# Two batches fewer gathered from x in the lead-in, and counts moved between the layers of a graph network kernel

### Which function is being tuned?

```python
def conv(x, W1, W2, src, dst, n_nodes):
    ones = jnp.ones(src.shape[0], dtype=x.dtype)
    deg_out = jnp.clip(segment_sum(ones, src, n_nodes), 1.0)
    deg_in = jnp.clip(segment_sum(ones, dst, n_nodes), 1.0)
    norm = jax.lax.rsqrt(deg_out[src] * deg_in[dst])
    h_src, h_dst = x[src], x[dst]
    msg = (h_src @ W1 + h_src * h_dst @ W2) * norm[:, None]
    return x @ W1 + segment_sum(msg, dst, n_nodes)
h = relu(conv(x, W1_1, W2_1, src, dst, n))
h = conv(h, W1_2, W2_2, src, dst, n)
out = layernorm(x + h)          # over the 64 features
```

### What was edited?

Six batches instead of eight are gathered from x in the lead-in; the ring of layer zero stays at eight, so batches six and seven are gathered from the table by the layer itself, with their norms in the rows. One batch of norms instead of two is looked up at the end of the lead-in and five, instead of six, in layer zero, in its first five steps. Layer zero counts at every other step from 8 to 44 (19 batches, not 12), layer one at three of four steps up to 41 (32 batches, not 39). The turning of lanes and the picks of the lead-in are written as loops for any `AHEAD`.

```diff
@@ -63,11 +63,12 @@
 NORM_TILES = [(a, b) for a, b in zip([0] + NORM_END, NORM_END)]
 
 
-EARLY = 8
-EARLY_FRAMES = {0: (0, 6), 1: (6, EARLY)}
-assert all(8 * b <= FRAME_TILE[f + 1] + FRAME_SHIFT[f + 1] - BACK for f, (_, b) in EARLY_FRAMES.items())
-
-AHEAD = 2
+EARLY = 6
+EARLY_FRAME = 0
+assert 8 * EARLY <= FRAME_TILE[EARLY_FRAME + 1] + FRAME_SHIFT[EARLY_FRAME + 1] - BACK
+
+AHEAD = 1
+BEGUN = EARLY
 
 X_FIRST = 308
 X_LOADS = [(a, a + 44) for a in range(0, X_FIRST, 44)] + [(a, a + 41) for a in range(X_FIRST, FULL_TILES, 41)]
...
@@ -253,13 +254,10 @@
                 last = G.iota(k.place[:, i:i + n], pattern=[[1, n]], base=1, channel_multiplier=0, **free)
             last.then_inc(consts, 1)
             pool.wait_ge(extremes_made, 2)
-            for f, (b0, b1) in enumerate(EARLY_FRAMES.values()):
-                pool.wait_ge(rows_known, f + 1)
-                for b in range(b0, b1):
-                    for i in range(8):
-                        c = 8 * b + i
-                        G.indirect_dma_start(out=k.rows[:, b, i, 0:D], out_offset=None, in_=x,
-                                             in_offset=bass.IndirectOffsetOnAxis(ap=k.row_i[:, c:c + 1], axis=0)).then_inc(k.gathered[b], 16)
+            pool.wait_ge(rows_known, 1)
+            for c in range(8 * EARLY):
+                G.indirect_dma_start(out=k.rows[:, c // 8, c % 8, 0:D], out_offset=None, in_=x,
+                                     in_offset=bass.IndirectOffsetOnAxis(ap=k.row_i[:, c:c + 1], axis=0)).then_inc(k.gathered[c // 8], 16)
 
         @block.tensor
         def _(pe):
...
@@ -317,18 +315,28 @@
                 for n, f in enumerate(NORM_FRAMES[:-2]):
                     if i == LAST_PIECE[f] + 1:
                         differ(n)
+            differ(5)
+            differ(6)
+
+            def turn_lanes(b):
+                pe.wait_ge(k.lanes_hot, b + 1)
+                if b >= 2:
+                    pe.wait_ge(k.lanes_back, b - 1)
+                for i in range(8):
+                    last = nc.tensor.transpose(half(4 + b % 2)[:, i * P:(i + 1) * P], lane_hot[b % 2][:, :, i], ident16[:, :])
+                last.then_inc(k.lanes_turned, 1)
+            pe.wait_ge(deg_made, len(NORM_TILES))
+            for b in range(min(2, AHEAD)):
+                turn_lanes(b)
             for b in range(AHEAD):
-                pe.wait_ge(k.lanes_hot, b + 1)
+                pe.wait_ge(k.lanes_back, b + 1)
                 for i in range(8):
-                    last = nc.tensor.transpose(half(4 + b)[:, i * P:(i + 1) * P], lane_hot[b][:, :, i], ident16[:, :])
-                last.then_inc(k.lanes_turned, 1)
-                differ(5 + b)
-            pe.wait_ge(deg_made, len(NORM_TILES))
-            for c in range(8 * AHEAD):
-                pe.wait_ge(k.lanes_back, c // 8 + 1)
-                if c >= 2:
-                    pe.wait_ge(k.degree_picked, c - 1)
-                nc.tensor.matmul(bank[2 + c % 2][:, 0:TILES], lane_hot_t[c // 8][:, :, c % 8], k.deg[:, :], start=True, stop=True).then_inc(k.degree_met, 1)
+                    c = 8 * b + i
+                    if c >= 2:
+                        pe.wait_ge(k.degree_picked, c - 1)
+                    nc.tensor.matmul(bank[2 + c % 2][:, 0:TILES], lane_hot_t[b % 2][:, :, i], k.deg[:, :], start=True, stop=True).then_inc(k.degree_met, 1)
+                if b + 2 < AHEAD:
+                    turn_lanes(b + 2)
 
         @block.scalar
         def _(act):
...
@@ -367,19 +375,19 @@
             def lanes_over(b):
                 act.wait_ge(k.lanes_turned, b + 1)
                 act.wait_ge(piece_placed, 12)
-                A(lane_hot_t[b], half(4 + b)[:, 0:8 * P].rearrange("p (i l) -> p l i", i=8), ACT.Copy).then_inc(k.lanes_back, 1)
+                if b >= 2:
+                    act.wait_ge(k.degree_met, 8 * (b - 1))
+                A(lane_hot_t[b % 2], half(4 + b % 2)[:, 0:8 * P].rearrange("p (i l) -> p l i", i=8), ACT.Copy).then_inc(k.lanes_back, 1)
             for n, (a, b) in enumerate(NORM_TILES):
                 act.wait_ge(added, NORM_FRAMES[n] + 1)
                 A(k.number16[:, a + 1:b + 1], node_grid[:, BACK + a:BACK + b], ACT.Copy).then_inc(number16_made, 1)
-                if n == 5:
-                    lanes_over(0)
-                if n == 6:
-                    lanes_over(1)
                 act.wait_ge(deg_made, n + 1)
                 A(root[:, a:b], k.deg[:, a:b], ACT.Sqrt).then_inc(root_made, 1)
                 if n == 0:
-                    act.wait_ge(rows_known, len(EARLY_FRAMES))
+                    act.wait_ge(rows_known, 1)
                     A(lane16[:, :], k.grid[:, 1, BACK:BACK + 8 * EARLY], ACT.Copy).then_inc(lanes_read, 1)
+            for b in range(AHEAD):
+                lanes_over(b)
             act.wait_ge(k.found, 1)
             A(root_up[:, :], k.degree[:, 0:8 * AHEAD], ACT.Sqrt).then_inc(k.root_found, 1)
 
...
@@ -558,16 +569,18 @@
             norms(4)
             add(7)
             add(8)
+            degrees(5)
             lane_hots(0)
-            lane_hots(1)
-            degrees(5)
             degrees(6)
             norms(5)
             norms(6)
             dve.wait_ge(norm_made, len(NORM_TILES))
             row_numbers(8 * EARLY, CHUNKS)
-            for c in range(8 * AHEAD):
-                pick(c)
+            for b in range(AHEAD):
+                if b + 1 < AHEAD:
+                    lane_hots(b + 1)
+                for c in range(8 * b, 8 * b + 8):
+                    pick(c)
             early_norms()
 
 
...
@@ -578,12 +591,12 @@
 GROUP = [(t, t + 8) for t in range(0, TILES - 8, 8)] + [(TILES - 8, TILES - 4), (TILES - 4, TILES)]
 GROUPS = len(GROUP)
 GN = 8
-RINGS = (EARLY, 4)
+RINGS = (8, 4)
 BANKS = 3
 
 
-COUNT_AT = [{s: (s - 9) // 3 for s in range(9, 44, 3)}, {}]
-COUNT_AT[1] = {s: len(COUNT_AT[0]) + i for i, s in enumerate(s for s in range(45) if s not in (7, 14, 21, 28, 35, 42))}
+COUNT_AT = [{s: (s - 8) // 2 for s in range(8, 45, 2)}, {}]
+COUNT_AT[1] = {s: len(COUNT_AT[0]) + i for i, s in enumerate(s for s in range(42) if s % 4 != 3)}
 COUNTS = [[COUNT_AT[l][s] for s in sorted(COUNT_AT[l])] for l in range(2)]
 
 
...
@@ -768,7 +781,7 @@
 
         @block.gpsimd
         def _(pool):
-            for b in range((EARLY, 0)[l], BATCHES):
+            for b in range((BEGUN, 0)[l], BATCHES):
                 done(pool, rows_scaled if l == 0 else summed, b - RING + 1)
                 for i in range(BATCH[b]):
                     c = FIRST[b] + i
...
@@ -1040,7 +1053,7 @@
 
             def norm_of(b):
                 r, q, d = root_up[:, :], square_up[:, :], k.degree[:, 8 * b:8 * b + 8]
-                dve.wait_ge(k.root_found, b)
+                dve.wait_ge(k.root_found, b - AHEAD + 2)
                 step(V.reciprocal(r, r))
                 step(V.scalar_tensor_tensor(q, r, -0.5, r, ALU.mult, ALU.mult))
                 step(V.tensor_tensor(q, q, d, ALU.mult))
...
@@ -1649,7 +1663,7 @@
             k = Kept(keep, ctx, weights)
             with ExitStack() as first:
 
-                k.rows = keep("rows", [P, EARLY, 8, ROW], F32, first)
+                k.rows = keep("rows", [P, RINGS[0], 8, ROW], F32, first)
 
                 k.degree, k.ident16 = keep("degree", [P, 8 * EARLY], F32, first), keep("ident16", [P, P], F16, first)
 
```

More of the change, by code:

```diff
@@ L143, in prepare @@
         lane16 = sb("lane16", [P, 8 * EARLY], F16)
-        lane_hot = [hot[1][:, :, 40 + 8 * j:48 + 8 * j] for j in range(AHEAD)]
-        lane_hot_t = [hot[2][:, :, 40 + 8 * j:48 + 8 * j] for j in range(AHEAD)]
+        lane_hot = [hot[1][:, :, 40 + 8 * j:48 + 8 * j] for j in range(2)]
+        lane_hot_t = [hot[2][:, :, 40 + 8 * j:48 + 8 * j] for j in range(2)]
         picks = spreads_of[:, :, :, :, :].rearrange("p j a w r -> p (j a w r)").rearrange("p (n t) -> p n t", t=TILES)
@@ L497, in lane_hots @@
                 dve.wait_ge(lanes_read, 1)
-                V.tensor_tensor(lane_hot[b], k.lanes8[:, :, :], lane16[:, 8 * b:8 * b + 8].unsqueeze(1).to_broadcast([P, P, 8]), ALU.is_equal).then_inc(k.lanes_hot, 1)
+                if b >= 2:
+                    dve.wait_ge(k.lanes_turned, b - 1)
+                V.tensor_tensor(lane_hot[b % 2], k.lanes8[:, :, :], lane16[:, 8 * b:8 * b + 8].unsqueeze(1).to_broadcast([P, P, 8]), ALU.is_equal).then_inc(k.lanes_hot, 1)
             def pick(c):
                 dve.wait_ge(k.degree_met, c + 1)
-                V.scalar_tensor_tensor(picks[:, c], k.place[:, 0:TILES], k.grid[:, 0, BACK + c:BACK + c + 1], bank[2 + c % 2][:, 0:TILES],
+                if c >= 16:
+                    dve.wait_ge(k.degree_picked, c - 15)
+                V.scalar_tensor_tensor(picks[:, c % 16], k.place[:, 0:TILES], k.grid[:, 0, BACK + c:BACK + c + 1], bank[2 + c % 2][:, 0:TILES],
                                        ALU.is_equal, ALU.mult, accum_out=k.degree[:, c:c + 1]).then_inc(k.degree_picked, 1)
@@ L536, in _ @@
                 add(f - 1)
-                if f - 1 in EARLY_FRAMES:
```

(9 more changed lines are left out.)

### What did one profiled run look like?

How to read it: one execution, slowest core, us unless ns; L and a number is a source line. 1 busy time by engine, 2 the same in 40 slices (tenths; PEclk the granted TensorE clock), 3 DMA queues, 4 the chain that set the end, 5 groups by cost and what they waited for, 6 DMA issues and landing times. The chain is left out here.

```text
span 1738.5 us, 33540 instructions
## 1 busy us (share of the span) xinstructions
PE 1026.9 (59%) x13068; PEld 904.0 (52%) x13068; DVE 1012.6 (58%) x2423; ACT 754.3 (43%) x2768; POOL 832.5 (48%) x819
## 2 busy tenths in 40 slices
PE   2661566465655655665567336666666666666666
PEld 2640355454644544555467326565655555555565
DVE  8992556355544553554558525566565666666556
ACT  3000133354444553544559303444444445545445
POOL 5885432455354454444530465555554555555540
PEclk9999985666666665666779667677676777777777
DMA  9761101111111111111111312232433333232222
GB/s 211 198 237 21 17 13 29 36 47 45 32 46 34 42 47 36 42 35 43 46 41 48 84 32 41 64 63 64 82 63 64 64 65 65 64 62 61 60 61 51
DMA packets 148701, 106.59 MB, mean 61 GB/s; under 512 B 115832, under 2 KB 128568, under 8 KB 147900
## 3 DMA queue, kind: packets, MB, share of 16 engines
q1 hardware_dynamic: 122856, 71.17, 15.2%
q0 software_dynamic: 25472, 32.83, 10.9%
q10 hardware_dynamic: 212, 0.42, 0.1%
HBM read 59.24 MB, written 45.11 MB: 60 GB/s over the span
## 5 line engine op out<-in xcount | busy, mean ns | idle before, releaser
L775 POOL DMA_INDIRECT c_rows<-table,k_row_i x398 | 386.0, 970 | 409.0 <-PE c_sum L808 227.5
L775 POOL DMA_INDIRECT k_rows<-table,k_row_i x334 | 330.4, 989 | 410.3 <-DVE c_yr L1065 319.7
L808 PE MATMUL c_sum<-c_rows,c_sel 128*128 128x64 bf16 x4665 | 263.2, 221 | 268.7 <-issue 247.2
L899 ACT ACTIVATE c_uvt<-c_turn 128x512 f32<-128x512 f32 x196 | 106.6, 596 | 644.2 <-PE c_turn L840 502.9
L808 PEld LDWEIGHTS c_sum<-c_rows,c_sel 128*128 128x128 bf16 x4665 | 227.8, 118 | 302.9 <-issue 298.8
L1104 DVE TENSOR_TENSOR c_sum<-c_sum,c_own 128x512 f32<-128x512 f32 x94 | 65.6, 698 | 426.4 <-PE c_sum L808 333.9
L833 PE MATMUL c_out<-k_wcat,c_uvt 128*128 128x64 f32 x1504 | 227.7, 315 | 137.4 <-ACT c_uvt L899 112.5
L833 PEld LDWEIGHTS c_out<-k_wcat,c_uvt 128*128 128x128 f32 x1504 | 215.1, 227 | 159.3 <-ACT c_uvt L899 128.3
L808 PE MATMUL c_sum<-c_yr,c_sel 128*128 128x64 bf16 x1555 | 225.4, 223 | 50.8 <-issue 42.1
L1055 DVE TENSOR_SCALAR c_sel<-k_place,k_grid 128x512 bf16<-128x512 f16 (+2 forms) x796 | 232.1, 357 | 39.0 <-PE c_sum L808 39.0
L808 PE MATMUL c_sum<-c_rest,c_sel 128*128 128x64 bf16 x1555 | 223.7, 222 | 48.4 <-issue 48.3
(11 more groups left out here) (203 smaller groups left out, 1323.8 us busy)
## 6 DMA issues: line engine op xcount, KB each, us to landing
table<-c_y SPq DMA_DIRECT2D x48, 384.0 KB
out<-c_y SPq DMA_DIRECT2D x48, 256.0 KB
c_res<-in_x SPq DMA_DIRECT2D x46, 256.0 KB
c_rows<-table,k_row_i POOLq DMA_INDIRECT x398
k_rows<-table,k_row_i POOLq DMA_INDIRECT x334
table<-k_xh SPq DMA_DIRECT2D x1, 3640.0 KB
table<-k_xh SPq DMA_DIRECT2D x2, 1820.0 KB
table<-k_xh SPq DMA_DIRECT2D x1, 3542.5 KB
```

Source lines behind the costliest of these rows:

```text
L775: nc.gpsimd.indirect_dma_start(out=rows[:, b % RING, i], out_offset=None, in_=tables[l], in_offset=bass.IndirectOffsetOnAxis(ap=k.row_i[:, ...
L808: last = nc.tensor.matmul(p_sum[g % BANKS][:, t - GROUP[g][0], :], sel[:, b % 2, i, n * P:(n + 1) * P], part[:, i], start=first and q == 0 ...
L899: last = A(uvt[:, g % 2, h:h + 4, :], turn_bank(g, h)[:, :, :], ACT.Copy)
```

### How long did it take before?

| | before |
|---|---|
| time, median of 3 (lowest to highest) | 1741.52 us (1734.59 to 1744.24) |
| profiled execution: its own time, its span | 1740.09 us, 1738.5 us |
| mean granted TensorE clock | 0.742 |
| granted clock, 200 to 240 us; 240 to 300 us; 500 to 600; 1100 to 1200 | 1.00; 0.61; 0.63; 0.70 |
| first matmul of layer zero's sums (L808) | 171.84 us |
| first count's VectorE work (L1089), at the end of step nine | 360.8 us |
| a gather of layer one, the first on the chain of waits | 984.79 us |
| count matmuls (L818), 500 to 600 us; 1100 to 1200 us | 16 in 4.38 us; 48 in 9.59 us |
| busy: PE, DVE, ACT, POOL | 1026.9, 1012.6, 754.3, 832.5 us |

### What was predicted before the run?

It took GpSimd's gathers to bound the end of the lead-in; -20 (lead-in) - 4 (lookups) + 3 (count difference and clock) = -21 us, from 1741.5 to 1720 us, range 1706 to 1736.

### Did it help?

About level: a run takes 0.3% more time than it did.

The change made the kernel a little slower: 1739.74 us median against 1734.9 us before, ratio 1.003 with a 95% interval of 1.0019 to 1.0041. Both are medians of 42 executions; the 1741.52 us of the table before was a median of three. The prediction was 1720 us: 21 us faster than the 1741.5 it started from, 15 us faster than 1734.9.

The account below looks back on a forecast made before the run.

Parts of the forecast that it names:

- The end of the lead-in, -20 us: End of the lead-in, only GpSimd at work: sixteen fewer gathers at 1.25 us each take 20 us off the path.
- The sixteen gathers in layer zero cost nothing: Head of layer zero: 20 us of issue, rows wanted six steps later, GpSimd mostly idle, so no cost.
- One step of lookups fewer, -4 us: Layer zero: one step fewer carries lookups, whose eight picks take 10.4 us inside a step; 4 us off.
- Seven counts, +14 in layer zero and -14 in layer one: Seven counts move from layer one to layer zero, 2 us each in either: about +14 and -14 us.
- A clock that falls earlier, part of the +3 us: TensorE's clock falls a little earlier from 1.00 to 0.61; +3 us for this and the counts' difference together.
- The rival I named: Counts cost 4 us each in layer zero, layer one's ring of four gives nothing back: +28 - 24 = +4, 1746 us.

Follow-up runs that it names:

- the changed kernel with the burst spread out: The changed kernel, but GpSimd in layer zero runs at most six batches ahead instead of eight; 1740.88 us, ratio 1.0022 to the kernel before.

### Why was the prediction wrong, and where it was right?

The main cause of the result is that the work taken out of the lead-in was not removed but moved, into a layer in which it costs nearly as much. GpSimd's gathers stood alone at the end of the lead-in, and taking 16 of them away let layer zero begin 21.9 us earlier (166.5 to 144.6 us). In layer zero TensorE slows down while gathers are issued: in one pair of stretches of the changed kernel 4.4 matmuls a us with them and 11.2 right after them. With 32 gathers left out of the middle of that layer the kernel took 1708.4 us, not 1737.1, so each costs 0.9 us there (0.7 to 1.1), and 16 cost about 14 us. In the profiled executions the cost stands where the sixteen are now issued: the first step of layer zero took 35.1 us instead of 17.3, 1.1 us a gather. The early batches alone, without the moved counts, made the kernel only 9.0 us faster (1728.1 us): 22 gained, 13 given back. On top of that come the seven counts moved into layer zero, 11.5 us when they were moved alone.

- *The end of the lead-in, -20 us:* right. It gave 21.9. GpSimd was the last engine there before and after, and VectorE, done at 128.3 us where 141 was forecast, did not take over.
- *The sixteen gathers in layer zero cost nothing, since their rows are wanted six steps later and GpSimd is mostly idle waiting for slots:* this step failed. It put at nothing what measured some 14 to 18 us. That its rows are wanted late hides how long a gather takes to land, not what it does to the other engines when it goes out. The waits of GpSimd for VectorE, 319.7 us, were 40% of the layer, not most of it, and showed only that the ring was full, not that a further gather would be free. The trace of before held the sign: from 900 to 960 us, with the gathers of layer zero over, TensorE made 938 matmuls in 60 us, and from 500 to 600 us, with 48 gathers, 703 in 100 us, and the last full steps of the layer took 7.5 to 8.5 us where the first 41 took 17.6 on average (the last ones carry neither lookups nor counts).

```profile
500.00:600.00 100.00, 59.14 (x703) 51.50 (x700) 48.36 (x112) 45.41 (x166) 47.66 (x48) 0.63 0.17 41
...
900.00:960.00 60.00, 48.81 (x938) 46.45 (x936) 53.04 (x125) 53.88 (x197) 1.32 (x2) 0.93 0.14 50
```

  (Kernel before; the columns are the stretch, its length, busy time and instructions of PE, PEld, DVE, ACT and POOL, then granted clock, DMA share and GB/s; the two lines stand in two answers by windows.) I had read that difference, if at all, as the clock's, 0.63 against 0.93. But in the changed kernel 157 matmuls in 14 us, from 505 to 519 us, ran at 0.66.
- *One step of lookups fewer, -4 us:* about right. No run has it alone, but the traces show its place. Measured from the start of layer zero, the changed kernel is 18.1 us behind the kernel before at VectorE's second cut (it cuts one batch's rows into parts in each step) and 12.2 at the ninth, before it counts for the first time: 5.9 us less. In the changed kernel with the burst spread out, which up to there issues as many gathers as the kernel before, the same stretch was 5.7 us shorter than before. With these sizes the early part is -21.9 + 18.1 - 5.9 = -9.7 us, and 9.0 faster was measured.
- *Seven counts, +14 in layer zero and -14 in layer one:* the first was about right, the second failed. With the counts alone moved the kernel was 11.5 us slower (ratio 1.0066), 1.6 us a count, and layer one did not get shorter (763.7 against 763.1 us; 760.6 to 764.5 in all six traces). Whether the 11.5 us are the counts' own work is not shown: the three traces with 19 counts in layer zero, at every other step, all fall into steps of 7.6 and 26.6 us in turn in its middle, with the gathers in runs of sixteen, and those with 12 counts do so much less. No run kept 19 counts at other steps. Layer one goes at the pace of its ring of four batches: in the trace of before the joins of a group (VectorE's addition that ends a group's sums, once a step) came every 14.80 us in steps with a count (37 of them) and every 14.90 us without (6); in the changed kernel 14.77 (30) and 14.86 (13). GpSimd's gathers of layer one, kernel before:

```profile
1309.28 0.94 POOL L775 DMA_INDIRECT c_rows<-table,k_row_i  x1 [0.31 <-issue]
1315.46 0.95 POOL L775 DMA_INDIRECT c_rows<-table,k_row_i  x1 [5.24 <-PE c_sum L808]
```

  Eight gathers take 10 us of issue, then GpSimd waits 5 us for TensorE to be through with a batch. The count comes just behind those sums, at 1316.74 us, 1.90 us long, when the next gathers are already going out; that it lies outside the loop for this reason is my reading, that its absence gave nothing back is measured.
- *A clock that falls earlier, part of the +3 us:* it did not. TensorE's granted clock left 1.00 between 240 and 250 us in the kernel before and between 250 and 260 us in the changed one, and its mean over layer zero was 0.71 and 0.73. In the kernel with the early part alone it had fallen by 210 us, and the layer's third step, from 205 to 226 us, took 21.1 us at 0.50 to 0.67, as it did at 1.00 in the changed kernel.
- *The rival I named*, counts at 4 us in layer zero and nothing back from the ring of four, had the second half right. Its sum (1746) came near by luck: a count costs 1.6 us and not 4, and the gathers, which it left free, make up the rest.

The parts sum to the whole: -9.0 for the early part and +11.5 for the counts is +2.5 us, and +3.3 to +7.1 was measured for both together, with an uncertainty of some 3.6 us on either part.

What stays open is why TensorE gets on so slowly while gathers are issued. The trace names nothing that ends these gaps ("issue"). Nor does a run separate the issue of a gather on GpSimd from its transfer, which follows at once: leaving a gather out removes both. The operations themselves are no longer under gathers: a pick of VectorE takes 0.62 us with them and without, a matmul of the sums 0.19 to 0.24 us with them, where its mean over the whole kernel is 0.22. It is the gaps between them that grow. The Trainium skill (SBUF — State Buffer, Who interferes with whom) states that a DMA never contends with a compute engine; the lengths of the operations agree with that, but on the time of this kernel the gathers weigh 0.9 us each. The Trainium skill (Runtime: NRT & Kernel Launch, Instruction fetch mechanics) calls the cost of going from one fetched block of instructions to the next mostly hidden. In the slow stretch from 485 to 505 us of the changed kernel TensorE had a gap about every microsecond, and its view of the DMA queues has one packet on the instruction queue q8, so such fetches do not stand at the single gaps; what does, no run tells.

### What carries over to other kernels?

Before work is moved off an exposed end into a "hidden" place, ask what the other engines do while it runs there: compare instructions per microsecond in stretches with it and without it, at a like clock. That an engine idles and its results are early shows that its latency is hidden, not that its work is free; leave some of it out to price it. And work taken from a stage that goes at the pace of a ring may buy nothing: seven counts taken from layer one gave back 2 us at most. Look first whether the work lies inside the loop that frees the slots.

### What did the runs show of the hardware?

- While GpSimd issued indirect DMAs back to back (one each 1.25 us), TensorE, in the middle of layer zero and once a few gathers in, ran one to four matmuls at a time with gaps of 0.5 to 1.2 us, and ran on at once when they ended: 87 matmuls in 20 us, then 157 in 14 us. While the gathers went out its operations came at an even pace, one start about every 0.7 us (weight loads at 498.07, 498.77, 499.50, 500.21 and 500.90 us), which is not the 1.25 us of the gathers. In layer one, from 1100 to 1600 us of the kernel before, it started 6.5 matmuls a us while gathers went out and 13.0 otherwise.
- Two engines that hand a small job to and fro (matmul, pick, matmul) suffer more: the 1.30 us of such a turn became waits of 6.9 and 12.3 us under a burst of 24 gathers. Spreading the burst took these long waits away (35.1 to 17.3 us for the step), and the time came back near the end of the layer, where the last gathers then fell.
- The time of one kernel varied by 15 us between executions (1718.7 to 1733.7 us for the early part alone, ten of them), so a single profile does not price a change of 10 us. As the lead-in and layer one agree within 4 us over the traces, most of this is likely layer zero's, which was traced once for each kernel.
